# Cross-attention queries by seven block products in place of eight, in a new slot order

## The diff under test

Queries of groups 0 and 1 stay as they were. For groups 2 to 7 the 512 x 512 x 1024 query product of each pair of heads is cut into 2 x 2 x 2 blocks and made by seven block products (Strassen, in Winograd's form) in place of eight: 14 products of 6 matmuls for a group, where there were 8 tiles of 12. Sums and differences of row blocks are made once, in group 0; those of weight blocks by GpSimd, four for each pair. All products use one PSUM bank (bank 0), each beginning after the one before it has been copied out (8 of a group by ScalarE, to `qc` or `part`) or added (6 by VectorE, to the kept sums). Three of the seven add onto what the bank still holds from the product before. ScalarE rounds the weight blocks and GpSimd takes their rests, into a ring of seven. The order in a slot is now transposes, scores, a product, output, a second product in six of eight slots, values. `aT_h` and `aT_l` have one buffer in place of two, and the engines of the middle groups have no loop any more. Several tiles change places in the on-chip memory, and loads are issued at other points of the slots.

```diff
+                    wsum = sb("wsum", [P, 4, 2, P], F32, r6)
+                    part = sb("part", [P, 4, DM], F32, r6)
+                    wraw = sb("wraw", [P, 2, KT, P], F32, r6)
...
+        P1, P2, P3, P4, P5, P6, P7 = range(1, 8)
+        ORDER = ((0, P1), (0, P6), (0, P7), (0, P4), (0, P2), (1, P1), (1, P6), (1, P7), (1, P4), (1, P2),
+                 (0, P5), (0, P3), (1, P5), (1, P3))
+        KEPT = (P1, P6, P7, P4)
+        RING = 7
+        T1, T2, T4, T3 = range(4)
+        DONE_IN = ((13,), (0, 1), (2, 3), (4, 5), (6, 7), (8, 9), (10, 11), (12,))
+        SPLIT_IN = (((1, 3), (1, 4)), ((1, 5),), ((1, 6), (1, 7)), ((1, 8), (1, 9)), ((1, 10), (1, 11)), ((1, 12),),
+                    ((1, 13), (2, 0)), ((2, 1), (2, 2)))
...
+            def product(n, i):
+                u, p = ORDER[i]
+                if i > 0:
+                    pe.wait_ge(q_kept, kept_number(n, i - 1))
+                if i > 4:
+                    pe.wait_ge(q_added, added_number(n, i - 1))
+                if i == 0:
+                    if n == 2:
+                        pe.wait_ge(q_copied, 16)
+                    else:
+                        pe.wait_ge(q_added, added_number(n - 1, 13))
+                pe.wait_ge(wb_l_ready, product_number(n, i))
+                t = {P5: T1, P6: T2, P7: T3, P4: T4}.get(p)
+                if t is None:
+                    h, k = {P1: (0, 0), P2: (0, 1), P3: (1, 1)}[p]
+                    xh, xl = row_block(0, h, k), row_block(1, h, k)
+                else:
+                    if n == 2 and u == 0:
+                        pe.wait_ge(xc_l_ready, t + 1)
+                    xh, xl = combined(0, t), combined(1, t)
+                wh, wl = ring_block(wq_h, n, i), ring_block(wq_l, n, i)
+                begin = p in (P1, P2, P5)
+                for k in range(2):
+                    pe.matmul(bank[0][:, :], wh[:, k, :], xh[:, k, :], start=begin and k == 0, stop=False,
+                              skip_group_check=True)
+                    pe.matmul(bank[0][:, :], wh[:, k, :], xl[:, k, :], start=False, stop=False, skip_group_check=True)
+                    mm = pe.matmul(bank[0][:, :], wl[:, k, :], xh[:, k, :], start=False, stop=(k == 1),
+                                   skip_group_check=True)
+                mm.then_inc(product_ready, 1)
+            def next_scores(g, b):
+                if b < 6:
+                    cross_scores(g, b + 2)
+                elif g < NG - 1:
+                    cross_scores(g + 1, b - 6)
+            def cross_out_before(g, b):
+                if b > 0:
+                    cross_out(g, b - 1)
+                elif g > 0:
+                    cross_out(g - 1, 7)
...
+            def middle_group(g):
+                for b in range(NB):
+                    at = [(g if i == 13 else g + 1, i) for i in DONE_IN[b]]
+                    at = [(n, i) for n, i in at if n >= 2]
+                    cross_turn(8 * g + b, b)
+                    if b != 6:
+                        next_scores(g, b)
+                    if at:
+                        product(*at[0])
+                    cross_out_before(g, b)
+                    if b == 6:
+                        next_scores(g, b)
+                    if len(at) > 1:
+                        product(*at[1])
+                    cross_values(8 * g + b, g, b)
...
+            def block_round(n, i):
+                u, p = ORDER[i]
+                if p in (P1, P2, P4):
+                    act.wait_ge(wraw_in, 16 * (2 * (n - 2) + u + 1))
+                else:
+                    act.wait_ge(wsum_ready, 4 * (2 * (n - 2) + u) + {P5: 1, P7: 2, P6: 3, P3: 4}[p])
+                if product_number(n, i) > RING:
+                    act.wait_ge(product_ready, product_number(n, i) - RING)
+                else:
+                    act.wait_ge(q_ready, 13 + i // 2)
+                act.activation(ring_block(wq_h, n, i), block_source(n, i), ACT.Copy).then_inc(wb_h_ready, 1)
+            def keep(n, i):
+                u, p = ORDER[i]
+                act.wait_ge(product_ready, product_number(n, i))
+                if p in (P1, P4):
+                    act.wait_ge(scores_ready, A_UNITS + 8 * (n - 1) + 4)
+                    dst = qc[:, 2 * u + (p == P4), 0:DM]
+                else:
+                    if n > 2:
+                        act.wait_ge(q_added, added_number(n - 1, (13 if u else 11) if p == P6 else (12 if u else 10)))
+                    else:
+                        act.wait_ge(xc_l_ready, 4)
+                        if u == 0:
+                            act.wait_ge(wb_l_ready, product_number(2, 2))
+                    dst = part[:, 2 * u + (p == P7), :]
+                act.activation(dst, bank[0][:, :], ACT.Copy).then_inc(q_kept, 1)
...
+            def middle_group(g):
                 for b in range(NB):
                     s = 8 * g + b
+                    at = [(g if i == 13 else g + 1, i) for i in DONE_IN[b]]
+                    at = [(n, i) for n, i in at if n >= 2]
+                    attended_round(s - 1)
                     probs_round(s, b)
+                    exps(A_UNITS + s + 1, (b + 1) % 4)
+                    if at and ORDER[at[0][1]][1] in KEPT:
+                        keep(*at[0])
+                    if g == 1 and b == 0:
+                        block_round(2, 2)
+                        combined_round(T3)
+                    for ahead, i in SPLIT_IN[b]:
+                        if g + ahead < NG:
+                            block_round(g + ahead, i)
+                    if b == 0:
                         for e in range(NE):
                             wd_round(g, e, False)
+                    if b == 1:
                         v_round(g, 1)
+                    if b == 5:
                         v_round(g + 1, 0)
+                    if len(at) > 1 and ORDER[at[1][1]][1] in KEPT:
+                        keep(*at[1])
...
+            def weight_sums(n, u):
+                at = 2 * (n - 2) + u
+                pool.wait_ge(wraw_in, 16 * (at + 1))
+                if (n, u) == (2, 0):
+                    pool.wait_ge(xc_l_ready, T4 + 1)
+                elif (n, u) == (2, 1):
+                    pool.wait_ge(q_ready, 16)
+                if u:
+                    pool.wait_ge(wb_l_ready, product_number(n, 2))
+                elif n > 2:
+                    pool.wait_ge(wb_l_ready, product_number(n - 1, 11))
+                w11, w12, w21, w22 = (wraw[:, c, 2 * k:2 * k + 2, :] for c in range(2) for k in range(2))
+                s1, s2, s3, s4 = (sum_tile(n, u, j) for j in range(1, 5))
+                pool.tensor_tensor(s1, w21, w22, ALU.add).then_inc(wsum_ready, 1)
+                pool.tensor_tensor(s3, w11, w21, ALU.subtract).then_inc(wsum_ready, 1)
+                pool.wait_ge(wsum_ready, 4 * at + 1)
+                pool.tensor_tensor(s2, s1, w11, ALU.subtract).then_inc(wsum_ready, 1)
+                pool.wait_ge(wsum_ready, 4 * at + 3)
+                pool.tensor_tensor(s4, w12, s2, ALU.subtract).then_inc(wsum_ready, 1)
+            def block_rest(n, i):
+                pool.wait_ge(wb_h_ready, product_number(n, i))
+                pool.tensor_tensor(ring_block(wq_l, n, i), block_source(n, i), ring_block(wq_h, n, i).bitcast(F32),
+                                   ALU.subtract).then_inc(wb_l_ready, 1)
...
+            def middle_group(g):
                 for b in range(NB):
                     s = 8 * g + b
+                    co_subtract(s)
+                    if b == 1:
+                        weight_sums(g + 1, 1)
+                    if b == 5 and g + 2 < NG:
+                        weight_sums(g + 2, 0)
+                    normalise(A_UNITS + s + 1, (b + 1) % 4)
+                    if g == 1 and b == 0:
+                        block_rest(2, 2)
+                    for ahead, i in SPLIT_IN[b]:
+                        if g + ahead < NG:
+                            block_rest(g + ahead, i)
...
+            def query_add(n, i):
+                u, p = ORDER[i]
+                dve.wait_ge(product_ready, product_number(n, i))
+                dve.wait_ge(q_kept, kept_number(n, {P2: 5 * u, P5: 5 * u + 2, P3: 5 * u + 1}[p]))
+                if p == P2:
+                    out = kept = qc[:, 2 * u, 0:DM]
+                else:
+                    dve.wait_ge(scores_ready, A_UNITS + 8 * n)
+                    out, kept = qc[:, 2 * u + (p == P5), DM:2 * DM], part[:, 2 * u + (p == P5), :]
+                dve.tensor_tensor(out, bank[0][:, :], kept, ALU.add).then_inc(q_added, 1)
...
+            def middle_group(g):
                 for b in range(NB):
                     s = 8 * g + b
+                    at = [(g if i == 13 else g + 1, i) for i in DONE_IN[b]]
+                    at = [(n, i) for n, i in at if n >= 2]
+                    attended_rest(s - 1)
                     probs_rest(s, b)
+                    if b != 6:
+                        next_mask(s, b)
```

(133 more changed lines are left out.)

259 lines of the change are left out of this document (207 added, 52 removed).

## The program it belongs to

```python
x = layernorm(x + self_attention(x))          # 32 heads of 16
Q = (x @ Wq.T).reshape(b, s, 8, 4, 128)       # Wq: 4096 x 512
K, V = ctx @ Wk.T, ctx @ Wv.T                 # 8 heads of 128
probs = softmax(causal(Q K^T * 128 ** -0.5))
x = layernorm(x + (probs @ V) @ Wd.T)         # Wd: 512 x 4096
W = mean_w + mean(abs(w - mean_w)) * sign(w - mean_w)      # for w1, w2, w3 of the FFN
x = layernorm(x + (silu(x @ W1.T) * (x @ W3.T)) @ W2.T)    # width 1792
```

## The kernel as it stood

| what | before |
|---|---|
| time, median of 3 runs | 1033.02 us (1032.87 to 1035.25) |
| the profiled execution, its own time | 1032.74 us |
| its span | 1030.9 us |
| TensorE (PE) busy | 990.6 us, 96% |
| VectorE (DVE) busy | 635.0 us, 62% |
| ScalarE (ACT) busy | 485.3 us, 47% |
| GpSimd (POOL) busy | 349.0 us, 34% |
| TensorE clock granted, mean | 0.993 of full speed |
| share of TensorE in the chain that ended last | 83% |

### One profiled run, no edit

The page is one execution under the profiler, slowest core; times in us unless marked ns, Lnnn a source line. Parts: engine busy times, 40 slices in busy tenths (PEclk is TensorE's granted clock), DMA queues, the critical chain, the costliest instruction groups (busy, mean ns, idle before and its releaser), DMA issues.

```text
span 1030.9 us, 17052 instructions
## 1 busy us (share of the span) xinstructions
PE 990.6 (96%) x4850; PEld 789.3 (77%) x4850; DVE 635.0 (62%) x2155; ACT 485.3 (47%) x1531; POOL 349.0 (34%) x324
## 2 busy tenths in 40 slices
PE   7999999999799999999999999999988999999996
PEld 5776666666478888888888888888866788888884
DVE  4666767767635455554645555464588776777645
ACT  4447767776734454544545454454554222222313
POOL 1034455554504333242433324243155220222002
PEclk9999999999999999999999999999999999999998
DMA  6840000001214232332423233242132332223002
GB/s 222 254 137 19 21 23 22 21 12 33 71 37 128 72 119 82 89 114 72 127 71 117 81 96 109 70 128 61 40 131 77 123 122 81 81 81 122 0 0 82
DMA packets 78962, 86.29 MB, mean 84 GB/s; under 512 B 4800, under 2 KB 56128, under 8 KB 78912
## 3 DMA queue, kind: packets, MB, share of 16 engines
q1 hardware_dynamic: 78912, 85.70, 26.5%
HBM read 79.39 MB, written 6.29 MB: 83 GB/s over the span
## 4 chain that ended last, share of the span: by engine, by line
PE 83%; DVE 5%; issue 5%; ACT 2%; POOL 2%; DMA 2%; SPq 0%; POOLq 0%; ACTq 0%; DVEq 0%
PE bank L395 22%; PE bank L397 22%; PE bank L396 22%; PE bank L642 5%; PE bank L533 3%; PE bank L652 2%; PE bank L541 2%; POOL prob L1034 2%; PE bank L569 1%; PE bank L567 1%; PE bank L554 1%; DVE prob L1271 1%; DMA wqkv_r<-wqkv_dram 1%; DMA wv_r<-wv_dram 1%; DVE stats L1570 1%
## 5 line engine op out<-in xcount | busy, mean ns | idle before, releaser
L1034 POOL TENSOR_TENSOR prob<-prob,rinv 128x512 f32<-128x512 f32 x128 | 134.1, 1048 | 246.8 <-DVE rinv L1279 246.8
L855 ACT ACTIVATE prob<-prob,nmax 128x128 f32<-128x128 f32 x512 | 198.8, 396 | 1.7 <-DVE nmax L1271 1.7
L1271 DVE CUSTOM_DVE_ANT_0 prob<-bank,consts 128x128 f32<-128x128 f32 x512 | 117.6, 285 | 36.2 <-issue 36.2
L832 ACT ACTIVATE qc<-bank 128x512 f32<-128x512 f32 x64 | 38.3, 599 | 167.1 <-PE bank L397 167.1
L1400 DVE TENSOR_TENSOR pT_l<-bank,pT_h 128x512 fp32r<-128x512 f32 x64 | 44.1, 690 | 116.5 <-ACT pT_h L932 116.5
L395 PE MATMUL bank<-xnT_h,wq_h 128*128 128x512 f32 x256 | 105.8, 413 | 2.1 <-ACT xnT_h L817 1.5
L395 PE MATMUL bank<-wd_h,aT_h 128*128 128x512 f32 x256 | 106.1, 414 | 1.0 <-DVE aT_l L1405 0.5
L397 PE MATMUL bank<-xnT_h,wq_l 128*128 128x512 f32 x256 | 100.5, 393 | 0.0
L397 PE MATMUL bank<-wd_h,aT_l 128*128 128x512 f32 x256 | 100.5, 393 | 0.0
L396 PE MATMUL bank<-xnT_l,wq_h 128*128 128x512 f32 x256 | 100.5, 393 | 0.0
L396 PE MATMUL bank<-wd_l,aT_h 128*128 128x512 f32 x256 | 100.1, 391 | 0.0
(11 more groups left out here) (139 smaller groups left out, 2273.0 us busy)
## 6 DMA issues: line engine op xcount, KB each, us to landing
cw<-fw_dram SPq DMA_DIRECT2D x56, 192.0 KB, 2.7
cm<-fm_dram SPq DMA_DIRECT2D x56, 192.0 KB, 2.7
fw<-fw_dram SPq DMA_DIRECT2D x21, 512.0 KB, 3.5
fm<-fm_dram SPq DMA_DIRECT2D x21, 512.0 KB, 4.3
wq_r<-wq_dram SPq DMA_DIRECT2D x32, 256.0 KB, 2.9
wd_r<-wd_dram SPq DMA_DIRECT2D x32, 256.0 KB, 3.3
v_scratch<-v_st SPq DMA_DIRECT2D x16, 256.0 KB, 3.4
v_r<-v_scratch SPq DMA_DIRECT2D x16, 256.0 KB, 2.8
```

The lines of the kernel that those rows point to most:

```text
L832: act.activation(qc[:, e, bass.ts(h, 512)], bank[i][:, :], ACT.Copy).then_inc(q_copied, 1)
L855: a = act.activation(prob[:, i, e, :], prob[:, i, e, :], ACT.Exp, bias=nmax[:, i, e:e + 1], scale=-1.0, accum_out=rsum[:, i, e:e + 1])
L1034: pool.tensor_tensor(prob[:, i], prob[:, i], bcast(rinv[:, i, :], P, True), ALU.mult)\
L1271: m = dve.tensor_tensor_reduce(prob[:, i, e, :], score_bank[:, bass.ts(e, P)], cmask, -scale, 3.4e38, ALU.add, ALU.min, nmax[:, i, e:e + 1])
```

## On the chip

Slower: a run takes 2.3% more time than it did.

The changed kernel takes 1057.1 us (median of 4 runs, 1053.3 to 1058.4) against 1032.9 us before (median of 4): a ratio of 1.0229, 95% interval 1.0211 to 1.0247. It is slower by 24 us, where 1020 us was forecast. The profiled execution took 1053.3 us, its span is 1051.5 us, the mean clock granted to TensorE 0.985; in the other three runs it was 0.980 to 0.981.

What follows compares the result with a forecast made beforehand. TensorE was taken to bound the changed stage. Fewer matmuls (16.5 us) and the new order (about 4) gave about 20 us, less 8 us given back, 12 to 13 net: 1020 us, range 1011 to 1030.

Steps and rivals of the forecast that it cites:

- a matmul less is worth 0.23 us: Query products on TensorE: each removed matmul saves its start distance, not its 0.39 us duration; 72 matmuls, 16.5 us.
- The new order saves 0.09 us a slot: Order within a slot: one change from float32 to fp32r instead of two, in some 48 slots, about 4 us.
- The slots with one product, near 6 us: One-product slots fall to about 6 us; TensorE then waits, an estimated 1 us in each of six groups.
- The chain, put at near 6 us: Softmax work from transposes to transposes, with hand-overs, does not shrink: near 6 us a slot.
- another 2 to 3 us: Ends of the stage: group 1's first slot lacks a product, the last group loses filling query work; 2 to 3 us lost.
- The four rests of Wd are priced at 0.69 us each: VectorE's rests of Wd, 0.69 us each, where TensorE was above all expected to wait in one-product slots.
- Some 8 us are given back: Loss set against the gain, from one-product slots and the ends of the stage: 8 us, leaving 12 to 13 net.
- its term for the waits: TensorE waiting for the softmax chain in one-product slots: 1 us in each of six groups.
- the sums ahead of the normalisation make every slot wait 0.7 us: Slower case: GpSimd's weight sums and the query bank delay 48 slots, 34 us, giving 1047 us; chance of slower 0.08.
- the single query bank: Slower case, beside GpSimd's sums: one bank for all query products helps make every slot wait 0.7 us; chance of slower 0.08.
- That 1047 us: Kernel time in the slower case: 0.7 us in each of 48 slots, 34 us, 14 more than the gain.
- The chance of 0.08: Whole kernel: the probability given to ending slower, against 0.87 for faster and 0.05 for no change.

## Review

### Why the prediction was wrong

**Main cause.** The change took 72 matmuls away, worth 17 us, and made TensorE wait in slot 1 (the second of the eight sequences) of each of groups 1 to 6, where it had no gap before. At the end of that slot it waits 1.8 us in group 1 and 3.2 to 4.0 us in the others, 19 us in all, for GpSimd's normalisation. The wait is made by the order of the load queue and of GpSimd's: the load of the FFN weights' piece for slot 1 was put behind a new load of raw query weights that waits for GpSimd's rests of slot 0 (a rest is a float32 tile less its rounded part); GpSimd then takes the difference of that piece late, has four weight sums (2.9 us) behind it, and only then the normalisation that the next transposes need. With that one load moved ahead and nothing else changed the kernel took 1035.8 us in place of 1057.1, and this wait was gone; with the sums moved behind the normalisation instead, 1035.6 us, with 1.2 to 2.1 us of it left. Either edit breaks the chain, and both together gave no more (1036.5 us).

**Second cause.** The rests of query weights, now GpSimd's, run in slot 0 beside VectorE's four rests of Wd, and these take 1157 ns on the mean where they took 685: 1.2 to 1.5 us each beside GpSimd's work, 0.68 without it. The rest of aT, the transposed output of the heads, stands behind them, and TensorE waits for it at the start of slot 1: 3.0 us in group 1 and 0.96 in the others, 8 us in all, and 1.8 us in each of the others once the load is early. With the load early, the sums behind the normalisation and GpSimd held until those four rests are made the kernel took 1022.1 us, another 14 us less and 1.0% under the kernel before.

Point by point:

- *TensorE bounds the stage, and a matmul less is worth 0.23 us, 72 of them 16.5 us.* Right. Two products fit in a slot of 7.50 us and a slot with one takes 6.13, 1.37 less for six matmuls, which is 0.228 each. The waitless group is 57.3 us against 60.1, over six groups 17 us. With the waits nearly gone, groups 2 to 6 became 2.1 us shorter on the mean.
- *The new order saves 0.09 us a slot, 4 us in all, as float32 and fp32r work alternate once and not twice.* Wrong, it saves nothing. The transposes and scores are float32, the wide products fp32r. The timeline of the changed kernel (start us, duration, what):

```profile
497.41 0.60 PE L754 MATMUL bank<-consts,prob 128*128 128x128 f32 x4
...
497.84 1.06 PE L744 MATMUL bank<-kT,qc 128*128 128x128 f32 x8
...
498.65 0.48 PE L803 MATMUL bank<-xnT_h,wq_h 128*128 128x512 f32 x1
...
498.97 0.39 PE L805 MATMUL bank<-xnT_l,wq_h 128*128 128x512 f32 x1
```

  The transposes, ahead of another float32 group, take 0.43 us from start to start where they took 0.35 ahead of an fp32r matmul, so what the first fp32r matmul after them no longer pays is paid here. A slot of 27 wide matmuls is 7.50 us in both kernels.
- *The slots with one product, near 6 us, will make TensorE wait for the softmax chain, 1 us a group.* The length was right, the wait was not there: slots with one product take 6.13 to 6.15 us in all kernels that have them. The chain, put at near 6 us, did not bind. Its sum also read the exponentials as 0.6 us each; they follow each other at 0.39 us in both traces, 0.8 us less for four.
- *The first slot of group 1 has no product, and the last group loses query work that filled it: another 2 to 3 us.* Right in size. That slot takes 5.12 us where a slot of the same work without a wait takes 4.76, and the last group became 2.2 us shorter where its 18 matmuls less are worth 4.1: 2.3 us lost together.
- *The four rests of Wd are priced at 0.69 us each.* This term was mis-sized: 4.4 us for four in the changed kernel, beside GpSimd's normalisation and two rests of query weights, and 5.2 us when the difference falls beside them too; 3.3 us with GpSimd held back. Nothing was added for two engines that work on the same memory at once.
- *Some 8 us are given back: a wait of 1 us in each of six groups, in the slots with one product, and 2 to 3 us at the ends.* This is the step that failed, by its term for the waits. They were reckoned from durations of work and none from the order of a queue that only issues loads. TensorE waits 4.1 to 5.0 us in each of the six groups, 27 us in all and not 6, and in slot 1, a slot with two products. With the lower clock around the waits, groups 1 to 6 lose 39 us where the removed work gave 17, and are 22 us longer. The changed kernel has the order in its load queue, where `wraw_load(g + 1, 1)` waits for the rest of a block in slot 0 and `co_load(g, 1)` comes after it, one turn of `b` later:

```python
                    if g < NG - 1:
                        co_load(g, b)
                    if b == 0 and 0 < g < NG - 1:
                        wraw_load(g + 1, 1)
```

- *It ends slower if the sums ahead of the normalisation make every slot wait 0.7 us, at 1047 us.* The sums ahead of the normalisation are one half of the cause and the order of the load queue is the other: one slot in eight loses 4.6 to 6.8 us, and the same sums ahead of the normalisation in slot 5 cost nothing. TensorE does not wait for the single query bank in groups 1 to 6 of the changed kernel. That 1047 us lies on the right side is in part luck. The chance of 0.08 was too small for a change that adds loads with waits of their own and 85 us of GpSimd work to a stage in which TensorE had no gap.
- *The clock* was left out of the sum. Around the waits there was often an episode at 1.2 GHz, in which the same wide matmuls start 0.43 us apart in place of 0.23. Groups 1 to 6 of the changed kernel, and one episode in them:

```profile
369.97:752.67 382.70, 355.47 (x1796) 297.66 (x1794) 219.50 (x793) 202.90 (x647) 197.24 (x225) 0.97 0.29 89
...
578.90:582.30 3.40, 3.40 (x12) 2.72 (x11) 2.68 (x14) 1.88 (x10) 1.48 (x2) 0.50 0.02 5
```

  There are five such stretches in these groups, 24 us in all, and none in the kernel before, where the same view has 1.00. Work done at half speed in 24 us costs 12 us at full speed, so an estimate is that up to 12 of the 39 us are the clock's and the other 27 the waits themselves. The clock's part is a consequence of the waits: with the load early, the sums behind and GpSimd held, the trace has no episode in these groups. Over the whole span the mean clock is 0.985 in the changed kernel, 0.989 with load and sums moved, and 0.996 with the hold as well, against 0.993 before, always for the traced execution.

The Trainium skill, in SBUF — State Buffer, section SBUF: two separate sides, says that VectorE and GpSimd share one pair of ports to SBUF, the on-chip memory of the tiles, as an exclusive lock, which a VectorE operation with two SBUF inputs contends for with a GpSimd operation that reads SBUF, and that the one that starts second is blocked for the whole instruction of the other. The traces agree in the main. The rests of Wd have two such inputs and go from 0.685 to between 1.21 and 1.51 us beside GpSimd; one that begins 0.1 us after a normalisation has begun ends 0.55 us after the end of it. The rests of pT and aT, with one input in PSUM, the matmuls' output memory, stay at 0.67 to 0.69 us, beside GpSimd's work too. The turns are not quite whole: one rest of Wd and one of query weights, which follow their own kind at 0.60 and 0.70 us alone, take 1.15 us together from start to start and not 1.30.

### What to carry to other kernels

A queue that only issues loads is an engine too: when a new load with a wait of its own is put ahead of an old one, follow what waits behind it, to the engine that stands for it and to the work queued behind that. Where the busiest engine has no gap at all, removed work is worth its issue distance (here 2.8 us a group), and a single wait of 3 us once a group eats it; so check the slot in which most one-off work meets (here slot 0 and 1: rests of Wd, rests of query weights, three kinds of loads, four sums), not the mean load of each engine. Price VectorE's work on two tiles of the on-chip memory from a stretch in which the other engine is as busy as it will be.

### What was not expected of the hardware

- VectorE and GpSimd slow each other: a 128x512 float32 subtraction with both inputs on chip takes 0.68 us beside an idle GpSimd and 1.21 to 1.51 us beside a working one, within one group of one trace; GpSimd's own steps there go from 0.73 to 1.2 us and from 1.0 to 1.46. The DMA engines moved 1 GB/s in the slow stretch and 122 GB/s in a fast one.
- The same edit (GpSimd held back for 2.4 us a group) gave 14 us with the one load early and the weight sums behind the normalisation, and cost 10 us without these two.
- Short waits can cost more than their length. With a wait of 1.8 us in slot 1, in the kernel with only the load moved, some groups kept the full clock (slot 1 of 9.57 us) and others fell to 1.2 GHz for 3.4 us (11.2 us). In the kernel with only the sums moved, with two waits of 0.96 and 1.2 to 2.1 us in groups 2 to 6 and of 3.0 and 1.4 us in group 1, the clock did not fall in any of them. Why one group falls and the next does not was not tried.
- Transposes followed by float32 scores take 0.43 us, followed by an fp32r matmul 0.35 us.
